# Four-layer graph network: table clear, bank waits, norm placement, an early load and written-out gathers

## The edit

The clear of `spread_v` moves from five DMAs on ScalarE's queue to 85 on SyncE's, spread between the stores of blocks. TensorE waits, before four steps, for the bank that the last of them needs instead of for four banks. The norm of each lot follows its residual within the third dense pass. For the dense pass of layer 2 the first chunk goes into the second half of the buffer and is loaded before the MLP, the others after the MLP's input is made; TensorE waits for `x` lot by lot. To free that half, `hidden` moves to `own_all`. GpSimd's two gather loops are written out in Python, so each gather reads its index straight from `srcT` or `relT`, without a copy into `idx`.

```diff
@@ buffers
-        idx = sb("idx", [P, 2 * GRP], I32)
-        hidden = (eT, uT)
+        hidden = tuple(own_all[:, 2200 + h * LOT * P:2200 + (h + 1) * LOT * P] for h in range(HL))
-                h = (0 if resident[0] is None else 1 if resident[1] is None else last_use.index(min(last_use))
-                     ) if fresh else resident.index(c)
+                h = (int(k == 4) if resident == [None, None] else resident.index(None) if None in resident
+                     else last_use.index(min(last_use))) if fresh else resident.index(c)
@@ GpSimd, gather_pass
-                def group(g, par, _):
-                    for b in range(GRP):
-                        eng.wait_ge(sem("idx_staged"), g * GRP + (staged + b + 1))
-                        nc.gpsimd.nop(nofuse=True)
-                        eng.wait_ge(sem("rows_turned"), (g + (base - 2)) * GRP + (b + 1))
-                        nc.gpsimd.nop(nofuse=True)
-                        fetch(par, b)
...
-                in_pairs(nc.gpsimd, 2, GR - 1, group)
+                for g in range(GR):
+                    for b in range(GRP):
+                        if g >= 2:
+                            eng.wait_ge(sem("rows_turned"), (g - 2) * GRP + (b + 1))
+                        at = g % 2 * GRP + b
+                        gather(rows[:, at, 0:d], tab, index[:, g * GRP + b:g * GRP + b + 1]).then_inc(sem(f"rows_landed{at}"), 16)
@@ GpSimd, attention_pass
-                eng.wait_ge(sem("spread_zeroed"), 16 * 5)
+                eng.wait_ge(sem("spread_zeroed"), 16 * GR)
...
-                    nc.gpsimd.tensor_copy(idx[:, a:b], srcT[:, bass.ds(g * GRP + a, b - a)]).then_inc(sem("att_idx_staged"), 1)
-                    eng.wait_ge(sem("att_idx_staged"), g * 2 + (part + 1))
-                    nc.gpsimd.nop(nofuse=True)
-                    for i in range(a, b):
-                        gather(rows[:, i, :], u_table, idx[:, i:i + 1]).then_inc(sem(f"att_rows_landed{i}"), 16)
...
-                with nc.gpsimd.Fori(1, GR, 1) as g:
+                for g in range(GR):
+                    for part, (a, b) in enumerate(PARTS):
+                        if g:
+                            eng.wait_ge(sem("att_u_turned"), (g - 1) * 2 + (part + 1))
+                        for i in range(a, b):
+                            gather(rows[:, i, :], u_table, srcT[:, g * GRP + i:g * GRP + i + 1]
+                                   ).then_inc(sem(f"att_rows_landed{i}"), 16)
@@ SyncE
+            wide = spread_v.rearrange("n d -> (n d)")[0:E * D].rearrange("(p n z) -> p n z", p=128, z=GE)
+            eng.wait_ge(sem("zeros_ready"), 1)
             for j in range(NST):
+                for n in range(j * GR // NST, (j + 1) * GR // NST):
+                    eng.dma_start(wide[:, n, :], zeros[:, :]).then_inc(sem("spread_zeroed"), 16)
                 eng.wait_ge(sem("blocks_copied"), (j + 1) * STORE)
...
             attention_loads()
-            eng.wait_ge(sem("x_new"), 2 * NL)
-            for c in range(NL):
+            load_blocks(4, 0)
+            eng.wait_ge(sem("mlp_input"), NL)
+            for c in range(1, NL):
                 load_blocks(4, c)
@@ TensorE
-                            need_tab[0:1, bass.ds(h * BODY + q * QUAD, 1)], engines=(mybir.EngineType.PE,),
+                            need_tab[0:1, bass.ds(h * BODY + (q * QUAD + QUAD - 1), 1)], engines=(mybir.EngineType.PE,),
...
+                        if k == 4 and n == 0 and i % LOT == 0:
+                            pe.wait_ge(sem("x_new"), NL + i // LOT + 1)
...
-            pe.wait_ge(sem("x_new"), 2 * NL)
@@ ScalarE
-                for n in range(5):
-                    act.dma_start(wide[:, n * 17:(n + 1) * 17, :], zeros[:, None, :].to_broadcast([128, 17, GE])
-                                  ).then_inc(sem("spread_zeroed"), 16)
...
-            for c in range(NL):
-                copy_sums(2, c)
+            for n in range(NL):
+                if n:
+                    root(LOTS[SEQ[2][n - 1]])
+                copy_sums(2, n)
+            root(LOTS[SEQ[2][NL - 1]])
@@ VectorE
-            done(V.tensor_scalar(need, bcol, float(QUAD), None, ALU.add))
+            done(V.tensor_scalar(need, bcol, 1.0, None, ALU.add))
...
             for c in SEQ[2]:
                 product_of(LOTS[c], D, residual)
-            for c in range(NL + 4):
-                if c < NL:
-                    norm_open(LOTS[c], tile_of(x))
-                if 1 <= c <= NL:
-                    norm_close(LOTS[c - 1], x[:, :, :], x[:, :, :])
-                    signal("x_new")
-                if c >= 4:
...
+                norm_open(LOTS[c], tile_of(x))
+                norm_close(LOTS[c], x[:, :, :], x[:, :, :])
+                signal("x_new")
+            for lot in LOTS:
+                dve.wait_ge(sem("products_copied"), lot[1])
+                for v in (tmp2n, tmp, k_node):
+                    on_halves(lot, lambda h: bend_down(h, v))
+                signal("uv_ready")
```

More of the change, by code:

```diff
@@ L352, in gather_pass @@
                 d, tab, index = GCN[k]
-                base = ORDER[k] * GR
-                staged = ORDER[k] * (GR + 2) * GRP
                 eng.wait_ge(sem(f"table_stored{k}"), 16 * NL)
-                def fetch(par, b):
-                    at = par * GRP + b
-                    gather(rows[:, at, 0:d], tab, idx[:, at:at + 1]).then_inc(sem(f"rows_landed{at}"), 16)
-                def group(g, par, _):
+                for g in range(GR):
                     for b in range(GRP):
-                        eng.wait_ge(sem("idx_staged"), g * GRP + (staged + b + 1))
-                        nc.gpsimd.nop(nofuse=True)
-                        eng.wait_ge(sem("rows_turned"), (g + (base - 2)) * GRP + (b + 1))
-                        nc.gpsimd.nop(nofuse=True)
-                        fetch(par, b)
-                for g in range(2):
-                    for b in range(GRP):
[L372 to L375, removed]
-                in_pairs(nc.gpsimd, 2, GR - 1, group)
-                group(GR - 1, (GR - 1) % 2, None)
+                        if g >= 2:
+                            eng.wait_ge(sem("rows_turned"), (g - 2) * GRP + (b + 1))
+                        at = g % 2 * GRP + b
+                        gather(rows[:, at, 0:d], tab, index[:, g * GRP + b:g * GRP + b + 1]).then_inc(sem(f"rows_landed{at}"), 16)
             def fetch_ends(k):
@@ L402, in attention_pass @@
                     gather(start_v[:, j, :], v_table, start_dst[:, j:j + 1]).then_inc(sem("start_v_landed"), 16)
[L404 to L407, removed]
-                    nc.gpsimd.tensor_copy(idx[:, a:b], srcT[:, bass.ds(g * GRP + a, b - a)]).then_inc(sem("att_idx_staged"), 1)
-                    eng.wait_ge(sem("att_idx_staged"), g * 2 + (part + 1))
-                    nc.gpsimd.nop(nofuse=True)
-                    for i in range(a, b):
-                        gather(rows[:, i, :], u_table, idx[:, i:i + 1]).then_inc(sem(f"att_rows_landed{i}"), 16)
-                for part in range(2):
-                    part_gathers(0, part, True)
-                with nc.gpsimd.Fori(1, GR, 1) as g:
-                    for part in range(2):
-                        part_gathers(g, part, False)
+                for g in range(GR):
[5 more added lines that the diff above has]
+                                   ).then_inc(sem(f"att_rows_landed{i}"), 16)
             attention_pass()
@@ L1112, in root, with norm_turn_take @@
                                      ).then_inc(sem("norm_roots"), 1)
-            def norm_turn_take(take):
+            def norm_turn_take(take, rooted=False):
                 for c in range(NL + 2):
-                    if c < NL:
+                    if c < NL and not rooted:
                         root(LOTS[c])
@@ L1138, in copy_blocks @@
                     nc.scalar.activation(bank(b, 128, CB), zeros[:, 0:CB], ACT.Copy).then_inc(sem("banks_zeroed"), 1)
-                wide = spread_v.rearrange("n d -> (n d)")[0:E * D].rearrange("(p n z) -> p n z", p=128, z=GE)
-                for n in range(5):
-                    act.dma_start(wide[:, n * 17:(n + 1) * 17, :], zeros[:, None, :].to_broadcast([128, 17, GE])
-                                  ).then_inc(sem("spread_zeroed"), 16)
                 act.wait_ge(sem("step_rows_landed"), 16 * 3)
@@ L1185, in take_uv @@
                 nc.scalar.activation(x6[:, i, :], bank(b, P, D, 3 * D), ACT.Copy).then_inc(sem("products_copied"), 1)
-            norm_turn_take(take_uv)
+            norm_turn_take(take_uv, True)
             attention_pass()
@@ L1432, in gcn_pass, with scan @@
                 kbase = GR
[L1434 to L1439, removed]
+                def scan(g, part):
                     a, b = PARTS[part]
-                    for i in range(a, b):
-                        dve.wait_ge(sem(f"rows_landed{par * GRP + i}"), (half + (half_base(k, par) + 1)) * 16)
-                        stage(g + 2, par, i)
```

(6 more changed lines are left out.)

## The program it belongs to

```python
x = _layernorm(x + L0(x, edge_index, edge_weight, ...))      # three GCN convolutions, 128 -> 32 -> 64 -> 128, elu between
x = _layernorm(x + L1(x, edge_attr_128, src, dst, ...))      # edge attention with a softmax per dst, then an MLP
x = _layernorm(x + L2(x, src, dst, edge_weight, ...))        # weighted segment sum, @ W, batch norm, two prelus
x = _layernorm(x + L3(x, weight, edge_weight, src, dst, edge_type_3))

# L1, the edge part
m = v[dst] + (e_ij @ w3)
attn = _edge_softmax(u[src] * m / sqrt(32), dst, n)
agg = segment_sum(attn * (k[dst] + _lrelu(e_ij @ w5)), dst)
# L2
agg = segment_sum(feat[src] * edge_weight[:, None], dst)
# L3
hr = einsum('ni,rio->rno', feature, weight)
h = relu(segment_sum(hr[rel_type, src] * norm[:, None], dst))
```

## The kernel as it stood

| stretch, us | what runs | PE busy | DVE busy | ACT busy | POOL busy | PE clock | DMA share |
|---|---|---|---|---|---|---|---|
| 120 to 600 | build, start of pass 0 | 371.78 | 327.14 | 208.92 | 233.57 | 0.93 | 0.53 |
| 600 to 860 | passes 0 to 2 | 194.19 | 30.88 | 15.51 | 0.00 | 0.81 | 0.67 |
| 860 to 900 | norms, uv products | 27.21 | 30.73 | 23.84 | 18.42 | 0.89 | 0.36 |
| 1000 to 1700 | attention | 521.21 | 554.04 | 460.43 | 511.01 | 0.95 | 0.78 |
| 1880 to 1960 | MLP, norms | 39.65 | 64.09 | 10.91 | 0.00 | 0.74 | 0.00 |
| 1960 to 2060 | dense pass of layer 2 | 81.50 | 2.75 | 4.04 | 0.00 | 0.88 | 0.75 |
| 2200 to 2860 | last gather pass | 288.96 | 221.47 | 212.54 | 520.40 | 0.50 | 0.45 |

### One profiled run, no edit

How to read it: one execution, slowest core, us unless ns; L and a number is a source line. 1 busy time by engine, 2 the same in 40 slices (tenths; PEclk the granted TensorE clock), 3 DMA queues, 4 the chain that set the end, 5 groups by cost and what they waited for, 6 DMA issues and landing times. The chain is left out here.

```text
span 2881.9 us, 43790 instructions
## 1 busy us (share of the span) xinstructions
PE 1819.6 (63%) x8170; PEld 1180.0 (41%) x8171; DVE 1531.7 (53%) x3466; ACT 1111.4 (39%) x2880; POOL 1529.0 (53%) x1280
## 2 busy tenths in 40 slices
PE   1378989766684777777767777465974444444441
PEld 1356666522232555555555555242442222222220
DVE  4269878511013787777777787781042333333334
ACT  0045545400003666666666666210033333333331
POOL 3157754200006777777777777400006878778775
PEclk9589999967796999999999999577975555555555
DMA  3683242696564788777777777306614444444443
GB/s 81 218 289 130 104 90 107 252 384 254 231 274 99 187 201 202 199 202 196 196 201 201 200 201 197 90 0 261 273 42 118 108 105 108 105 108 105 108 104 75
DMA packets 447824, 476.00 MB, mean 165 GB/s; under 512 B 119541, under 2 KB 405115, under 8 KB 442647
## 3 DMA queue, kind: packets, MB, share of 16 engines
q1 hardware_dynamic: 354663, 379.46, 42.9%
q0 software_dynamic: 82144, 68.71, 10.5%
q10 hardware_dynamic: 10960, 27.20, 3.0%
HBM read 312.91 MB, written 161.10 MB: 164 GB/s over the span
## 5 line engine op out<-in xcount | busy, mean ns | idle before, releaser
L348 POOL DMA_INDIRECT big<-rel_table,idx x425 | 513.5, 1208 | 442.9 <-SPq L648 313.7
L348 POOL DMA_INDIRECT big<-u_table,idx x425 | 570.9, 1343 | 226.7 <-POOL idx L408 146.2
L749 PE MATMUL PS<-big,xT 125*128 125x250 f32 x1488 | 357.3, 389 | 103.6 <-ACT PS L1157 78.1
L808 PE MATMUL PS<-ident,big 125*128 125x125 f32 x425 | 182.9, 469 | 356.4 <-ACT big L1008 355.9
L749 PEld LDWEIGHTS PS<-big,xT 125*128 125x128 f32 x1488 | 271.4, 192 | 189.2 <-issue 163.4
L319 POOL TENSOR_TENSOR xT<-xT,tmp 125x1024 f32<-125x1024 f32 x93 | 176.0, 1894 | 234.9 <-DVE xT L1535 234.7
L808 PEld LDWEIGHTS PS<-ident,big 125*128 125x128 f32 x425 | 77.3, 182 | 463.7 <-ACT big L1008 438.6
L1437 DVE COPY idx<-relT 125x1 int32 (+1 forms) x435 | 65.5, 153 | 348.0 <-DMA big<-rel_table,idx 281.0
L1008 ACT ACTIVATE big<-big,weightT 125x128 f32<-125x128 f32 x425 | 159.6, 397 | 227.6 <-DMA big<-rel_table,idx 226.8
L772 PE MATMUL PS<-big,x 125*32 125x500 f32 (+3 forms) x700 | 189.1, 620 | 90.8 <-issue 53.4
L1153 ACT ACTIVATE big<-PS 128x250 f32<-128x250 f32 x316 | 119.8, 380 | 252.4 <-PE PS L749 184.7
(11 more groups left out here) (256 smaller groups left out, 3951.6 us busy)
## 6 DMA issues: line engine op xcount, KB each, us to landing
big<-adj SPq DMA_DIRECT2D x40, 3125.0 KB, 17.0
adj<-big SPq DMA_DIRECT2D x79, 500.0 KB, 2.6
sums<-big SPq DMA_DIRECT2D x85, 336.0 KB
spread_v<-zeros ACTq DMA_DIRECT2D x5, 5312.5 KB, 49.5
sums<-big SPq DMA_DIRECT2D x85, 280.0 KB
sums<-big SPq DMA_DIRECT2D x85, 224.0 KB
big<-in_edge_attr SPq DMA_DIRECT2D x85, 168.0 KB
big<-spread_v SPq DMA_DIRECT2D x85, 168.0 KB
```

Source lines behind the costliest of these rows:

```text
L348: return eng.indirect_dma_start(out=dst_ap, out_offset=None, in_=tab, in_offset=bass.IndirectOffsetOnAxis(ap=index, axis=0))
L749: nc.tensor.matmul(PS[:, bass.ds(cur[r], CB)], hots[:, at * 128:(at + 1) * 128], masks[:, at * CB:(at + 1) * CB], start=False, stop=True, ...
L808: nc.tensor.transpose(bank(part, d, P, (i - a) * P), rows[:, par * GRP + i, 0:d], ident[0:P, 0:P]).then_inc(sem("rows_turned"), 1)
```

## Expected

Each place was priced from its own stretch, with the full storing queue (SyncE's) limiting the attention; 52 + 14 + 9 + 35 + 30 = 140 us gave about 2743 us. It predicted 2738 us, range 2660 to 2775.

## On the chip

Faster: a run takes 2.7% less time than it did.

The changed kernel takes 2804.88 us (median of four runs, 2803.54 to 2811.12) against 2883.68 us: a ratio of 0.9732 with a 95% interval of 0.9714 to 0.975. The profiled execution's span fell from 2881.9 to 2802.7 us, by 79.2 us, where 140 were forecast.

What follows compares the result with a forecast made beforehand.

Steps and rivals of the forecast that it cites:

- Build stage: Table clears and bank waits before the passes: 52 us from ending the wait, perhaps 14 us from the exact bank number.
- The stall: Build: TensorE's 52.2 us wait for a bank while ScalarE issues five table clears; claimed to go, 52 us.
- the exact bank need: Build: of the remaining 26 us of TensorE's wait, waiting for the exact bank number takes perhaps 14 us.
- Norms: Third pass: the norms move into a pass where VectorE idles; estimated gain 9 us.
- Layer two: Dense pass start: first chunk (21.6 us), loaded early and fed tile by tile, hides mostly under the norms; 35 us.
- Attention: 85 groups of 10.4 us: the full storing queue is not touched, so the loop becomes 10.0 us a group; 30 us.
- the 180 us by which GpSimd alone could be faster: Attention: without index copies GpSimd could run 8.3 us a group; if it alone paces, the loop gives over 100 us.
- The last pass: Final gathers stand 1.51 us apart with 0.30 us between, as the written-out scatters do; claimed gain nothing.
- way to 3000 us: Rival: straight-line gather code fetches slower, 850 gathers each 0.3 us further apart, costing 255 us; slower given 0.03.

## Afterwards

### Why the prediction was right in direction and too large by 61 us

**The main cause of the gain.** The largest part, 29 of 79 us, is the end of ScalarE's stall, less what the clear costs in its new place. The clear of the table `spread_v` was five DMAs of 5.4 MB each at the head of ScalarE's build work: ScalarE issued them until 156 us and TensorE waited 52.2 us at a stretch for the banks that ScalarE clears. With the clear on SyncE's queue that wait is gone; with the clear alone put back on ScalarE's queue it returned at 52.9 us, and the kernel took 2843.5 us, a ratio of 0.9831 to the kernel before instead of 0.9732. The rest is the dense pass of layer two with the MLP ahead of it (24.7 us), the attention (14.4 us) and the passes with the norms (10.5 us). The forecast added up 140 us, which gives about 2743 us, and named 2738; measured are 2804.88.

**Build stage: 66 us forecast, 29 measured. This is the step that failed most, and with it the forecast of 2738 us.** The stall was priced rightly at 52 us. The step that failed is that the clear's new place was taken to be free: no cost stood in the sum for it. The same 27 MB, spread over the build in 85 pieces, slow it: 83 batches of eight steps take 380.0 us instead of 358.9, eight batches 36.6 instead of 34.6, and the whole build gives 23 us back. Three runs show that it is the bytes. With the clear back on ScalarE's queue, or at the head of ScalarE's program, the batches took 357.4 and 357.9 us. With 85 DMAs of 16 bytes a row in the places of the pieces of 2500, they took 359.4 us.

The traces show what the bytes hold up. No matmul and no weight load got longer (the matmuls 388 ns, before 389), but the two register loads that TensorE's sequencer makes from on-chip memory before each four steps did: 162.3 us in sum against 143.6, which is 18.7 of the 21.2 us, and 143.7 us with the small pieces. Their length goes with the DMA engines' load. Of the loads in whose first 300 ns the 16 engines were over 60% busy, 115 of 130 took more than 400 ns in the changed kernel; of those with under 30%, 9 of 157 (before: 75 of 105, and 6 of 190). No run took the loads out of the loop, so that they alone make up the loss is not shown, nor which path they share with the DMAs.

The other term of this stage, 14 us for the exact bank need, was wrong. The prediction took the 26 us that TensorE waited beyond the stall, which the profile puts down to ScalarE's clearing of banks, for waits that a smaller need would shorten. With the exact need and the clear back on ScalarE the same wait was 23.4 us; with the old need put back in the changed kernel, the 83 batches took 379.9 us against 380.0, and the whole kernel stood at a ratio of 0.9749 (0.9733 to 0.9765) against 0.9732 (0.9714 to 0.975). It is worth nothing in the build, and at most about 5 us in all.

**Norms: 9 us forecast, 10.5 measured.** The norms were moved into the third dense pass, where VectorE sat idle. The stretch with the passes, the norms and the products behind them took 324.4 us before and 313.9 after; with the same code it took 314.1 to 319.0 us in the six other kernels, so the size is not sharp, and no run moved the norms alone.

**Layer two: 35 us forecast, 24.7 measured.** From the end of the MLP's matmuls to the end of the first chunk the sum was about right: 1925.2 to 2002.4 us before, 1883.2 to 1922.9 after, 37.5 us less. The step that failed is that the early load of that chunk was taken to be free. Its 6.4 MB run in the very stretch in which the sums of the attention are gathered; the DMA share there was 0.82 from 1771 to 1811 us, and VectorE waited 24.4 us instead of 11.4 for the first sums. With the load moved behind the MLP's input that wait was 10.7 us and the chunk was still there in time: from the end of the MLP to the end of the chunk it was 39.6 us against 39.7. The whole kernel then stood at a ratio of 0.9687 (0.9657 to 0.9716), about 13 us less, with intervals that just touch. The size of the 24.7 us is not sharp: with the same code the stretch took 303.2 to 312.2 us in six kernels, largely because the MLP's matmuls took between 71.7 and 84.0 us by the clock that was granted.
The Trainium skill (DMA: Bandwidth & Descriptors, "Issuing engines are not separate DMA queues") states that DMAs of all issuing engines run on the same 16 DMA engines and interleave. The trace agrees: with SyncE's load ahead of the MLP, the wait for GpSimd's first gathered sums was 24.4 us, without it 10.7.

**Attention: 30 us forecast, 14.4 measured.** The forecast said that SyncE's queue, which loads the edge rows and stores the sums, sets the pace and not GpSimd. That was right, and so the 180 us by which GpSimd alone could be faster did not come. GpSimd lost its copies of indices and waited for TensorE instead (162.8 us in 700), while SyncE's queue waited 3.6 us in 700. The term was mis-sized: the loop was taken to fall from 10.4 to 10.0 us a group and fell to 10.2, which is what one pass of that queue's issues takes. The kernel before showed as much: its queue issued the same loads of edge rows at 1398.90 and at 1409.20 us, a group or 10.3 us apart, not 10.0. Why it fell by even 0.2 us, with that queue's code untouched, is not shown. With that queue's loop written out, so that its issues need no register arithmetic, a group took 9.3 us, the attention 791.5 us instead of 866.0, and the kernel 2735.9 us, a ratio of 0.9462. The size of the 14.4 us is not sharp: the attention is the same code in the changed kernel and in five others of these runs, and took 860.0 to 875.1 us in them, against 880.4 before.

**The last pass: nothing forecast, nothing measured** (425 gathers from 2179.0 to 2820.6 us before, 2099.1 to 2741.0 after, 641.6 and 641.9 us). Its gathers were already 1.51 us apart and stayed so. The forecast's way to 3000 us was that each gather of the written-out code would stand 0.3 us further apart because the code is slower to fetch; that did not happen.

### What to carry to other kernels

Before an engine that computes is freed of its share of a loop, look at the queue that waits for nothing: here SyncE's, which waited under 10 us in 700, and whose loop was worth 74.5 us of the attention when it was written out. A bulk transfer taken off a blocked engine is not free in its new place; price its bytes against what runs there, and take the place where nobody waits for a small transfer. An early load is early enough when it lands just before its use, and earlier it takes the DMA engines from whatever is on the path.

### What the runs showed of the hardware that was not expected

- A large clear blocks the engine that issues it and, at the wrong moment, everybody else: put at the head of ScalarE's program, the five DMAs of the clear held ScalarE for 75.0 us, drove the DMA share to 1.00 for 80 us, and single small loads on SyncE's queue took 21.03 and 50.11 us to issue; in the changed kernel the same two took 2.24 and 18.86. The build started 84 us later.
- Spreading the same bytes thin does not make them free: with a DMA share of 0.50 in the build instead of 0.39, TensorE's steps were 6% slower (380.0 against 358.9 us for 83 batches) with no matmul longer. A sequencer's register load from on-chip memory is what got longer: 332 ns on the average when the DMA engines were under 30% busy as it began, 717 ns when they were over 60% busy.
- TensorE's granted clock lagged behind its work in the MLP. Before, TensorE took up work at 1853 us and ran at the lower level (1.2 GHz) until about 1877; after, from 1811 to about 1850 at a mean of 0.54; with the load moved, from 1800 to 1850 at 0.53. In the last of these stretches TensorE had a gap of 4.93 us after its first lot and 42.35 us of work in 50, mostly at 1.2 GHz. The same MLP with the same early load took 71.7, 71.7, 71.8, 78.0, 84.0 and 84.0 us in six kernels, at a granted clock of 0.75, 0.75, 0.76, 0.68, 0.62 and 0.62: up to 12 us that no edit made. The Trainium skill (TensorE: Matmul & The Clock Gate, "What's actually happening") states that the throttled clock is the default and that activity releases it. The trace agrees: the clock was 0.50 in the idle stretch from 1771 to 1811 us, and 0.97 from 1850 to 1860 us, with TensorE at work since 1811.
